# Fused attention and ternary FFN on 8 cores: where loads and stores around the output projection are issued, and in what order

## What was changed

The raw W_o parts get five buffers, and five parts are loaded while attention runs. The first group of q times v is loaded before attention's last two stores of it. In the output projection ScalarE computes the root of norm 3 of the tile before ahead of `yb`, VectorE scales that norm's mean ahead of its ternary work, ScalarE makes x3 ahead of its ternary work, and the stores of `x2s` and `x3s` and the residual loads move from SyncE's queue to ScalarE's. SyncE's list is left with the q times v loads, the 16 transposing loads of group 0 in one run, and the weight chunks behind them.

```diff
-        s_rwo = [sem(f"rawo_loaded{i}") for i in range(4)]
+        s_rwo = [sem(f"rawo_loaded{i}") for i in range(5)]
...
-        qv = [bf(128 + 2 * i, 2 * T) for i in range(2)]
+        qv = [bf(118 + 2 * i, 2 * T) for i in range(2)]
...
-        rawo = [bf(o, 4096) for o in (138, 146, 64, 72)]
+        rawo = [bf(o, 4096) for o in (130, 88, 64, 72, 194)]
...
-        qvb = [bf(122 + 16 * i, NK * T) for i in range(2)]
+        qvb = [bf(o, NK * T) for o in (138, 122)]
...
-        ring = [bf(o, 4096) for o in (194, 122, 130, 138)]
+        ring = [bf(o, 4096) for o in (194, 138, 122, 130)]
...
             for p in range(8):
-                pe.wait_ge(s_rwo[p % 4], NDMA * (p // 4 + 1))
+                pe.wait_ge(s_rwo[p % 5], NDMA * (p // 5 + 1))
...
                 nmr(tt, ln2, mv2[tt % 2], r2[tt % 2], nm2[tt % 2])
-                tern(NA + tt)
                 if tt:
                     nmr(tt - 1, ln3, mv3[(tt - 1) % 2], r3[(tt - 1) % 2], nm3[(tt - 1) % 2])
+                tern(NA + tt)
...
+            def xres_load(tt):
+                if tt == 0:
+                    se.wait_ge(s_o, 128)
+                elif tt == 1:
+                    se.wait_ge(s_wf, 56)
+                else:
+                    se.wait_ge(s_x2, tt - 1)
+                se.dma_start(out=xb2[tt % 2], in_=xn[tt * P:(tt + 1) * P, :]).then_inc(s_xb[tt % 2], NDMA)
+
+            def x3_root(tt):
+                rstd(tt, ln3, mv3[tt % 2], lg3, r3[tt % 2])
+
             def x3_make(tt):
-                rstd(tt, ln3, mv3[tt % 2], lg3, r3[tt % 2])
+
+                se.dma_start(out=x2s[tt * P:(tt + 1) * P, :], in_=yb[tt % 2]).then_inc(s_x2st[tt % 2], NDMA)
+                if tt + 2 < NTT:
+                    xres_load(tt + 2)
+                if tt == 0:
+                    se.wait_ge(s_qvst[0], 16 * NDMA)
+                    se.wait_ge(s_qvst[1], 16 * NDMA)
                 se.wait_ge(ln3[4], tt + 1)
                 if tt >= 2:
                     se.wait_ge(s_x3st[tt % 2], NDMA * (tt // 2))
                 se.activation(x3b[tt % 2], yb[tt % 2], AF.Identity, bias=nm3[tt % 2],
                               scale=r3[tt % 2]).then_inc(s_x3, 1)
-
+                se.wait_ge(s_x3, tt + 1)
+                se.dma_start(out=x3s[tt * P:(tt + 1) * P, :], in_=x3b[tt % 2]).then_inc(s_x3st[tt % 2], NDMA)
+
+            xres_load(0)
+            xres_load(1)
             for tt in range(NTT):
                 rstd(tt, ln2, mv2[tt % 2], lg2, r2[tt % 2])
+                if tt:
+                    x3_root(tt - 1)
...
+                if tt:
+                    x3_make(tt - 1)
                 tern_abs(NA + tt)
                 tern_sign(NA + tt)
-                if tt:
-                    x3_make(tt - 1)
+            x3_root(15)
             x3_make(15)
...
             def rawo_load(p):
-                if 2 <= p < 4:
+                if p in (1, 4):
+                    gp.wait_ge(s_o, 112 if p == 1 else 120)
+                elif p in (2, 3):
                     gp.wait_ge(s_fo, 8 * (p + 13))
-                elif p >= 4:
-                    gp.wait_ge(s_wf, 8 * (p - 3))
+                elif p >= 5:
+                    gp.wait_ge(s_wf, 8 * (p - 4))
...
-                if n == 8:
+                if n == 16:
                     rawo_load(0)
+                if n == 56:
                     rawo_load(1)
-                if n == 57:
                     rawo_load(2)
+                if n == 60:
+                    rawo_load(3)
+                    rawo_load(4)
                 tern_move(a_slot(n))
-            rawo_load(3)
-            for p in range(4, 8):
+            for p in range(5, 8):
                 rawo_load(p)
...
+            def qv_load(g):
+                if g == 1:
+                    sp.wait_ge(s_qvst[1], 15 * NDMA)
+                    sp.wait_ge(s_qv, 64)
+                    sp.wait_ge(s_wf, 48)
+                elif g > 1:
+                    sp.wait_ge(s_qvst[g % 2], 16 * NDMA)
+                    sp.wait_ge(s_b, 16 * (g - 1))
...
             for qq in range(32):
...
+                if qq == 29:
+                    sp.wait_ge(s_qvst[0], 15 * NDMA)
+                    qv_load(0)
...
-            xres_load(0)
-            xres_load(1)
-            qv_load(0)
             qv_load(1)
-            for tt in range(NTT):
-                if tt:
-                    x_stores(tt - 1)
-                    if tt + 1 < NTT:
-                        xres_load(tt + 1)
-                if tt in (4, 8):
-                    qv_load(tt // 4 + 1)
-                if 6 <= tt < 10:
-                    for k in range(4 * tt - 24, 4 * tt - 20):
-                        x3T_load(0, k)
-            x_stores(15)
+            qv_load(2)
+            for k in range(NK):
+                x3T_load(0, k)
+            qv_load(3)
...
-                    sp.wait_ge(s_b, (1, 48, 48, 64)[n])
+                    sp.wait_ge(s_b, (1, 48, 64, 64)[n])
```

More of the change, by code:

```diff
@@ L374, in tensor_program @@
                             h = pe.matmul(bk(BB[w % 7]), c_cwo[:, (2 * c + a) * P:(2 * c + a + 1) * P],
-                                          rawo[p % 4][:, a * 2048 + j * T:a * 2048 + (j + 1) * T],
+                                          rawo[p % 5][:, a * 2048 + j * T:a * 2048 + (j + 1) * T],
                                           start=(a == 0), stop=(a == 1))
@@ L866, in rawo_load @@
             def rawo_load(p):
-                if 2 <= p < 4:
+                if p in (1, 4):
+                    gp.wait_ge(s_o, 112 if p == 1 else 120)
+                elif p in (2, 3):
                     gp.wait_ge(s_fo, 8 * (p + 13))
-                elif p >= 4:
-                    gp.wait_ge(s_wf, 8 * (p - 3))
-                gp.dma_start(out=rawo[p % 4].rearrange("p (a j) -> p a j", a=2),
+                elif p >= 5:
+                    gp.wait_ge(s_wf, 8 * (p - 4))
+                gp.dma_start(out=rawo[p % 5].rearrange("p (a j) -> p a j", a=2),
                              in_=wo[256 * p:256 * p + 256, :].rearrange("(a n) j -> n a j", n=P)
-                             ).then_inc(s_rwo[p % 4], NDMA)
+                             ).then_inc(s_rwo[p % 5], NDMA)
             raw_load(0)
@@ L943, in sync_program @@
             sp.dma_start(out=cm[:, :], in_=cf[:, :]).then_inc(s_const, NDMA)
+            def qv_load(g):
[6 more added lines that the diff above has]
+                    sp.wait_ge(s_b, 16 * (g - 1))
+                sp.dma_start(out=qvb[g % 2].rearrange("p (c t) -> p c t", t=T),
+                             in_=qvs[g].rearrange("c p t -> p c t")).then_inc(s_qvl[g % 2], NDMA)
             for qq in range(32):
```

## The program it belongs to

```python
x = x + _layernorm(attn(_layernorm(x), W_q, W_kv, W_o))
x = x + _layernorm(ffn(_layernorm(x), W_fc, W_proj))
# attn, 16 heads of 128; x is (8, 2048, 2048)
q, kv = heads(x @ W_q.T), heads(x @ W_kv.T)
qf, kvf = normalize(fft(q)), normalize(fft(kv))      # each vector over its l2 norm
values = ifft(qf * cumsum(kvf, axis=1)).real
return values.reshape(B, S, D) @ W_o.T
# ffn, hidden 8192; ternary(): per 64 weights, sign times mean |w| where |w| is over about half of that mean
h = square(relu(x @ ternary(W_fc).T))
return rms_norm(h) @ ternary(W_proj).T
```

## The kernel as it stood

| | before |
|---|---|
| median of 3 runs | 3063.61 us (3061.48 to 3077.69) |
| profiled execution, its time | 3066.11 us |
| its span, slowest core (all cores) | 3064.3 us (3046.3 to 3064.3) |
| TensorE matmul, busy | 2774.4 us (91%) |
| VectorE, busy | 1128.2 us (37%) |
| ScalarE, busy | 1083.5 us (35%) |
| chain that ended last | PE 73%, DMA 8%, DVE 7%, issue 6%, ACT 5% |

### Profiler output for the unedited kernel

The page is one execution under the profiler, slowest core; times in us unless marked ns, Lnnn a source line. Parts: engine busy times, 40 slices in busy tenths (PEclk is TensorE's granted clock), DMA queues, the critical chain, the costliest instruction groups (busy, mean ns, idle before and its releaser), DMA issues.

```text
span 3064.3 us, 39669 instructions; the slowest of 8 cores (3046.3 to 3064.3 us)
## 1 busy us (share of the span) xinstructions
PE 2774.4 (91%) x14336; PEld 1343.3 (44%) x14336; DVE 1128.2 (37%) x1620; ACT 1083.5 (35%) x1265; POOL 173.2 (6%) x320
## 2 busy tenths in 40 slices
PE   3689999996997677888999999999999999999996
PEld 2344455542443233443444444444444444444443
DVE  2648888885575566664000210000210000210001
ACT  4557777773454566663000221000221000221001
POOL 0001111110000011111000000000000000000000
PEclk8799999998998799999999999999999999999998
DMA  6457777769499878886654674544654444654442
GB/s 171 111 93 141 158 161 164 166 145 201 140 267 233 246 173 177 169 174 167 176 159 152 203 265 155 156 153 142 219 195 150 148 141 151 216 170 149 140 146 102
DMA packets 204284, 516.66 MB, mean 169 GB/s; under 512 B 45248, under 2 KB 61632, under 8 KB 194368
## 3 DMA queue, kind: packets, MB, share of 16 engines
q1 hardware_dynamic: 153216, 304.38, 31.1%
q0 software_dynamic: 48576, 192.96, 28.9%
q10 hardware_dynamic: 2304, 16.78, 1.6%
HBM read 480.51 MB, written 117.44 MB: 195 GB/s over the span
## 4 chain that ended last, share of the span: by engine, by line
PE 73%; DMA 8%; DVE 7%; issue 6%; ACT 5%; SPq 1%; DVEq 0%; ACTq 0%; POOL 0%; POOLq 0%
PE pall L441 29%; PE pall L426 23%; PE pall L343 13%; DMA arena<-w1t 4%; PE pall L295 2%; PE pall L455 2%; PE pall L393 2%; ACT arena L678 2%; DMA arena<-qvs 2%; DVE small L500 1%; DVE small L586 1%; PE pall L309 1%; DVE arena L581 1%; ACT arena L784 1%; PE pall L331 1%
## 5 line engine op out<-in xcount | busy, mean ns | idle before, releaser
L426 PE MATMUL pall<-arena 128*128 128x512 bf16 x4096 | 903.1, 382 | 36.9 <-DVE arena L482 18.9
L441 PE MATMUL pall<-arena 128*128 128x512 bf16 x4096 | 904.9, 379 | 1.4 <-DVE arena L637 1.4
L426 PEld LDWEIGHTS pall<-arena 128*128 128x128 bf16 x4096 | 401.5, 99 | 528.8 <-issue 63.0
L441 PEld LDWEIGHTS pall<-arena 128*128 128x128 bf16 x4096 | 395.5, 98 | 455.7 <-issue 1.9
L343 PE MATMUL pall<-arena 128*128 128x512 bf16 x2048 | 489.7, 383 | 25.4 <-ACT arena L717 17.6
L647 DVE BATCH_NORM_STATS2 small<-pall 128x6 f32<-128x512 f32 x64 | 44.7, 699 | 887.5 <-PE pall L441 887.5
L829 ACT CAST arena<-pall 128x512 bf16<-128x512 f32 x64 | 37.6, 587 | 906.7 <-DVE small L647 906.7
L637 DVE TENSOR_TENSOR arena<-arena 128x512 bf16<-128x512 bf16 x256 | 108.6, 425 | 636.9 <-ACT arena L817 636.8
L817 ACT ACTIVATE arena<-pall 128x512 bf16<-128x512 f32 x256 | 151.8, 594 | 538.3 <-PE pall L426 537.7
L343 PEld LDWEIGHTS pall<-arena 128*128 128x128 bf16 x2048 | 197.2, 98 | 249.3 <-issue 40.0
L678 ACT ACTIVATE arena<-arena 128x2048 bf16<-128x2048 bf16 x128 | 245.3, 1916 | 102.6 <-DMA arena<-w1t 87.6
(11 more groups left out here) (61 smaller groups left out, 1363.6 us busy)
## 6 DMA issues: line engine op xcount, KB each, us to landing
arena<-w2s SPq DMA_DIRECT2D x128, 1024.0 KB, 5.4
arena<-w1s SPq DMA_DIRECT2D x98, 1024.0 KB, 6.1
arena<-w2t POOLq DMA_DIRECT2D x64, 512.0 KB, 7.8
w2s<-arena POOLq DMA_DIRECT2D x64, 512.0 KB, 4.0
arena<-w1t POOLq DMA_DIRECT2D x64, 512.0 KB, 8.3
w1s<-arena POOLq DMA_DIRECT2D x64, 512.0 KB, 4.2
arena<-xn ACTq DMA_DIRECT2D x16, 1024.0 KB, 5.9
arena<-xn SPq DMA_DIRECT2D x16, 1024.0 KB, 8.5
```

The costliest lines, as they stand in the source:

```text
L426: h = pe.matmul(b, w[:, o:o + P], x3[:, k * T:(k + 1) * T], start=(k == 0), stop=(k == NK - 1))
L441: h = pe.matmul(b, h2[:, o:o + P], w[:, :, k8, :], start=(k == 0), stop=(k == NM - 1))
```

## Measured

The kernel now needs 1.3% more time.

The changed kernel takes 1.0132 times the time of the kernel before (95% interval 1.0084 to 1.0181): about 40 us slower. The profiled execution is that of 3104.31 us.

The account below looks back on a forecast made before the run. The prediction took the kernel between attention and the FFN to be bound by waits, not matmuls. Its terms, -20 -13 -6 +3 -6 +4 = -38 us, gave 3026 us, range 3008 to 3047.

Parts of the forecast that it names:

- a stall of 16.71 us: Output projection: ScalarE waited for an x2 store behind four transposes; on ScalarE's queue the store escapes them, 13 us less.
- Loads moved into attention's end: Attention's last steps, TensorE fully busy: four raw parts and a q times v load now fall there, 4 us more.
- The fold: Fold of W_o, paced by raw parts: only three loads stay behind attention and the projection starts near 743, 20 us less.
- The early root of norm 3: Output projection: breaks the loop behind short waits of 1.57 us every two tiles, some 6 us less in all.
- The end: End of the projection: the last tile's ternary work now comes behind x3's 2.1 us and its store, 3 us more.
- The first chunk of weights: After the projection: the 12.17 us wait goes, but weight loads pace the stage behind, so half counts, 6 us less.
- The forecast's own way to the slower side: Issuing stores blocks ScalarE several us a tile and crowded last attention steps stall for weight tiles: 3070 us; slower 0.03.

## Looking back

### Why the prediction was wrong

The forecast was 3026 us, 38 us faster; measured was a kernel 1.0132 times as long (1.0084 to 1.0181), about 40 us slower.

**The main cause of the slowdown is the output projection, 260.4 us before and 314.7 after in the median of the cores (+54.4).** The other stages nearly cancel and take 20 us off that: attention +24.1, the fold of W_o -21.1, the gap behind the projection -1.0, the first FFN product -22.1. Two changes of DMA issue made it. With the whole DMA list of the projection put back on SyncE in its old order, and all else as changed, the stage took 256.2 us, and the kernel 1.0016 times its time before (0.9998 to 1.0035). With the stores left on ScalarE and only the 16 transposing loads spread again over four tiles, with the fourth q times v load between them, it took 270.6 us and the kernel 1.0039 (1.0019 to 1.0059). So the one run of transposes, with that load behind it, accounts for 44.1 of the 58.5 us between 314.7 and 256.2, and the move of stores and residual loads to ScalarE for 14.4, in that order of undoing; with the transposes spread, TensorE still waited 9.8 to 25.3 us for a q times v load on six cores, and on none with SyncE issuing all. The 14.4 us need not all be the second queue: with SyncE issuing all, an x2 store went out 3.7 us before ScalarE began the next tile's `yb` (851.71 and 855.45), while ScalarE issues it just behind that start (893.41 and 893.31), so a late landing is felt sooner. No run took the two apart.

**The step that failed: a stall of 16.71 us was to shrink by 13.** The forecast read it as order in SyncE's queue: the x2 store stood behind four transposes whose issue took 23.99 us, so another queue would free it. The same row can as well mean that four transposes hold up what all queues share, the DMA engines, and the runs bear that out. In the changed kernel 16 of them were issued in 111.13 us; their queue moved 2.06 MB in 120 us and its packets took 59.2% of 16 engines' time. The x2 stores beside them landed after 22.9 us in the median, and TensorE waited 33.5 us for ScalarE in the stage. With the same 16 loads made plain (the first FFN group then computes with blocks that are not transposed), the queue's packets took 11.4% of the engines' time from 850 to 1010 us instead of 53.8% for about as many bytes, the x2 stores landed after 10.7 us instead of 22.2, and none held TensorE up. Even with all issued by SyncE again, TensorE waited 8.3 to 19.2 us for ScalarE in the stage. The forecast also saw that the fourth q times v load was now behind all 16 transposes, in the diff, and put no price on it: the wait was 35.10 us. The load went out at 960.45 us instead of 921.86 and took 51.8 us to land instead of 18.1. Issued by ScalarE instead, it was waited for on no core, and the projection took 280.5 us, although the next store was then held in issue for 20.4 to 24.2 us and TensorE waited 14.95 to 20.39 us behind it.

**What it did not think of: a load on one queue is slow beside the stores on the other.** With no transposing at all, the same 2 MB load still took 76.3 us and TensorE waited 24.70 us for it. SyncE's packets of about 1 KB took 16.7% of the busy engines' time beside 50.3% for ScalarE's of about 6 KB, and about 1 MB of the 16 plain loads was still ahead of it. Before the change, such a load went out on the queue that also carried the stores, in its place in the order. That the size of the packets decides is argued from these counts and not shown: no run changed it alone. That the engines serve queues by turns is what the Trainium skill says in "DMA: Bandwidth & Descriptors", section "Queues, rings and completion order"; the packet counts (3152 and 2222) are compatible with it and don't prove it.

**Loads moved into attention's end: forecast +4 us, measured +24.1.** Attention ended at 723.9 us instead of 699.8. Ternary weight tiles come on GpSimd's queue too, and two raw loads in a row (1024 KB each in the trace) put one late. It happened at three places: near 290 us, where the first raw W_o load now goes out right behind a raw projection weight, and at the two pairs of steps 56 and 60. The times of L331, a matmul that comes twice in each of the 64 steps, show what each place cost (median of the six cores whose records are complete, and range):

| us | 32nd to 40th L331, near 290 us | 112th to 128th, the last eight steps |
|---|---|---|
| before | 36.9 (36.1 to 37.5) | 68.9 |
| changed | 43.9 (42.3 to 46.6) | 82.1 (80.1 to 85.9) |
| changed, loads two to five issued one at a time | 45.8 (43.8 to 47.3) | 69.8 (69.2 to 73.1) |
| changed, first load back at step 8, fourth and fifth behind attention | 36.4 (36.0 to 37.6) | 77.4 (76.6 to 79.7) |

So 7 us of the delay come from the place of the first load and 13 from the two pairs, and the same loads one at a time cost 1 us in the last eight steps. The early q times v load and the bytes themselves are not what stops TensorE there. The first place in the timelines of GpSimd and of TensorE in the changed kernel:

```profile
268.38 0.71 POOL L888 DMA_DIRECT2D arena<-wkv  x1 [4.28 <-PE pall L309]
269.08 0.73 POOL L898 DMA_DIRECT2D arena<-wo  x1
```

```profile
292.92 0.59 PE L331 MATMUL pall<-arena,cb 128*128 128x512 bf16 x1 [4.66 <-ACT arena L734]
```

The pair at step 56 and what followed, in the same timelines:

```profile
634.87 1.42 POOL L898 DMA_DIRECT2D arena<-wo  x2 [4.03 <-PE pall L309]
...
653.49 0.53 POOL L869 DMA_DIRECT2D arena<-w2t  x1 [5.06 <-DMA w2s<-arena]
```

```profile
659.85 0.59 PE L331 MATMUL pall<-arena,cb 128*128 128x512 bf16 x1 [4.86 <-ACT arena L734]
660.23 3.62 PE L343 MATMUL pall<-arena 128*128 128x512 bf16 x8
```

ScalarE's waits there, from 640 to 720 us, name the tile:

```profile
ACT arena L678 <- DMA arena<-w2t: 12.3, 2, 6.9
```

In the second of the two PE lines eight matmuls take 3.62 us, against 1.89 in full flow: after the stop of 4.86 us TensorE was for a while at the lower of its two levels, 1.2 GHz and not 2.4 (granted clock 0.94 from 640 to 660 us and 0.89 from 660 to 680, 1.00 from 600 to 640). With the first raw load put back to step 8 and the last two of the four put behind attention, so that only the pair at step 56 was left, attention ended at 711.8 us, but the fold took 53.3 us and the projection began at 765.9, no earlier than in the changed kernel (763.5).

**The fold: forecast -20 us, measured -21.1** (60.7 to 39.6 us), as argued: three loads behind attention instead of five. With +24.1 before it, the projection starts 3.0 us later than before the change. That cost was one of place and not of the bytes moved: with the first load at step 8 and the others one at a time, an estimate from the rows above (attention 1 us longer, a fold of 41.4 us) has the projection start 18 us earlier than before the change. No run has both.

**The early root of norm 3: forecast -6 us, about right in kind.** Before, the later pairs of tiles took 31.9 and 31.6 us from one ternary matmul group to the next (868.50, 900.36, 931.94). In the changed kernel a pair between the long stops takes 30.5 us, with a wait of 0.95 us in it, and with SyncE issuing again 29.8 us with one of 0.26. Over the stage it shows at best as 256.2 us against 260.4 before; no run undid the root alone.

**The end: forecast +3 us for ternary work behind x3, measured -1.0.** The wait there fell from 15.85 to 14.75 us. The 3 us were there: ScalarE's ternary work began 5.35 us after the last tile's `yb` (1081.50 to 1086.85) and not 2.67 (1038.93 to 1041.60). But `yb` itself began 7.2 us after the last projection matmul instead of 11.0, which the forecast left out; the early root is the likely reason.

**The first chunk of weights: forecast -6 us.** The wait of 12.17 us is gone. With it gone, the stage from the first FFN matmul to the first of the second FFN product took 372.1 us with the transposes spread and 369.0 with plain loads in their place; with SyncE issuing all and the wait back, 379.8. That is 8 to 11 us. In the changed kernel the stage fell by 22.1 us, to 358.7; where the rest comes from stays open. A delayed projection alone doesn't give it: the two runs that moved only raw W_o loads had one as long (319.0 and 314.5 us) and took 366.0 and 372.1 us here.

The forecast's own way to the slower side had half of it right: the crowded end of attention. Its other half, a ScalarE blocked by issuing, did not come in the changed kernel, where a store's issue took 0.33 us of it; it came only with a 2 MB load put on ScalarE's queue (20.4 to 24.2 us).

### What to carry to other kernels

A transfer that waits behind another in a queue may be waiting for the DMA engines and not for the queue; look at the share of the engines that the work ahead of it takes before moving it to a second queue, and price every load that a reordered list leaves behind a slow run. Keep transposing DMAs in small groups, and urgent loads ahead of them. Loads moved from a stage that waits for them into a full one delay what that stage itself waits for when two go out in a row ahead of it; here the same loads one at a time cost 1 us in the last eight steps.

### What the runs showed of the hardware that was not expected

- 16 transposing DMAs of 128 KB each, from DRAM into 128 partitions of bf16, kept SyncE's queue in issue for 111.13 us beside other traffic, and that queue's 2.06 MB took 59.2% of 16 DMA engines' time over 120 us. In groups of four before the change they took 54.0 us of issue (6.82, 8.01, 23.99 and 15.20). Beside the run, 1 MB stores on the other queue landed after 22.2 us in the median (850 to 1010 us), and after 10.7 with plain loads of the same size in its place.
- Behind a 2 MB load on ScalarE's queue the issue of the next store took 20.4 to 24.2 us of ScalarE on the eight cores.
- Two loads of 1024 KB in a row on GpSimd's queue, ahead of a ternary weight tile, cost TensorE a stop of 4.66 to 7.52 us near 290 us on each of the eight cores.
- A 2 MB load in packets of about 1 KB took 76.3 us beside a second queue with packets of about 6 KB; before the change such loads took 18.1 us in the median from 845 to 965 us, beside the transposes and with all in one queue:

```profile
arena<-qvs SPq DMA_DIRECT2D x2, 2048.0 KB, 18.1
```
